# Where the scale of the first weights stands in the start of a fused attention and expert kernel

### Which function is being tuned?

```python
# x: (4, 512, 512), ctx: (4, 512, 512), all f32; quantisation: fp8 with a scale per 1x128 (rows) or 128x128 (ctx) block
x = x + einsum("emk,enk->emn", quant_1x128(layernorm(x)), quant_128x128(ctx))
z = layernorm(x)
probs = softmax(z @ w_router)                      # 128 experts
topk_p, topk_idx = top_k(probs, 4)
topk_w = topk_p / sum(topk_p)
gate, up = z @ w_gate, z @ w_up                    # (T, 8, 256) each
basis = silu(gate) * up
p = amplitudes[..., 0]**2 + amplitudes[..., 1]**2  # (128, 8)
mix = p / sum(p)
mixed = einsum("tek,tki->tei", mix[topk_idx], basis)
out = einsum("teh,te->th", mixed @ w_down, topk_w * expert_scale[topk_idx])
out = out + (silu(z @ shared_w_gate) * (z @ shared_w_up)) @ shared_w_down
result = x + out
```

### Which lines change?

The scale of the first group of weights (router and shared gate and up) is taken after the context chunks on TensorE and after `stats(1)` on VectorE. Chunks and x are turned and kept in the order in which they come. On ScalarE the first two splits stand behind `norm2(0)`, the second and third behind `keep_z32`. `mixes`, the small normalisation of the amplitudes, moves on VectorE from ahead of `attention(0, ...)` to behind `lo_w(0)`. No operation is added or taken away.

```diff
@@ uses1(): order of uses of the second turning bank
-            out = lane("ctx", 0) + lane("w", 0) + [("x", 0)] + lane("w", 1) + [("x", 1)]
+            out = lane("ctx", 0) + [("x", 0)] + lane("w", 0) + lane("w", 1) + [("x", 1)]
@@ ScalarE
             keep_ctx(1)
+            keep_x(0)
             keep_ctx(2)
-            keep_x(0)
             keep_ctx(3)
-            split_w(0)
-            split_w(1)
             norm1(1)
             sum_w(4)
             norm2(0)
+            split_w(0)
+            keep_z32()
+            split_w(1)
             split_w(2)
-            keep_z32()
             sum_w(5)
             sum_w(6)
             silus(0, -1)
@@ TensorE
             turn_ctx(0)
+            turn_ctx(1)
+            turn_x(0)
+            turn_ctx(2)
+            turn_ctx(3)
             flip_w(0)
-            spread_w(0)
-            turn_ctx(1)
-            turn_ctx(2)
-            turn_x(0)
-            turn_ctx(3)
             for kc in range(KC):
                 attend(0, kc)
+            spread_w(0)
             turn_z32()
             route32()
@@ VectorE
             quantise_x(0)
-            lane_chain = lane_w(0)
             mask_ctx(2)
             round_ctx(2)
-            scales_w(lane_chain, 0)
             mask_ctx(3)
             round_ctx(3)
             stats(1)
-            mixes()
+            lane_chain = lane_w(0)
             attention(0, 0, 1, 2, 3)
             stats2(0)
+            scales_w(lane_chain, 0)
+            quantise_x(1)
             lo_w(0)
-            quantise_x(1)
+            mixes()
             lo_w(1)
```

### Where does the old version spend its time?

One profiled execution on the slowest core, in us unless ns is written; L12 is line 12 of the kernel. 1 busy time (PEld: TensorE's weight loads), 2 busy tenths in 40 slices (PEclk: granted clock), 3 DMA queues, 4 the chain that ended last, 5 costly groups with the idle time before them and its releaser, 6 DMA issues.

```text
span 576.5 us, 7855 instructions
## 1 busy us (share of the span) xinstructions
PE 534.0 (93%) x2576; PEld 254.6 (44%) x2576; DVE 395.6 (69%) x1123; ACT 235.6 (41%) x345; POOL 204.2 (35%) x236
## 2 busy tenths in 40 slices
PE   0349999989899999999999999999999999999997
PEld 0124444444344444444444444444444444444445
DVE  6977899898875777768474777776674747463322
ACT  4687886437134242323433342423334333423210
POOL 2541152625713135635414134735314141311111
PEclk9999999999899999999999999999999999999999
DMA  8724431022313213222123121224121311111110
GB/s 301 264 92 146 156 120 28 19 49 62 65 29 95 71 38 92 55 52 47 40 59 106 29 51 42 56 55 56 41 51 28 58 35 28 47 27 38 28 38 18
DMA packets 68184, 39.05 MB, mean 68 GB/s; under 512 B 55216, under 2 KB 55984, under 8 KB 68144
## 3 DMA queue, kind: packets, MB, share of 16 engines
q1 hardware_dynamic: 68144, 38.56, 25.6%
HBM read 21.24 MB, written 4.19 MB: 44 GB/s over the span
## 4 chain that ended last, share of the span: by engine, by line
PE 72%; DVE 8%; issue 3%; POOL 3%; ACT 1%; DMA 0%; SPq 0%; DVEq 0%; POOLq 0%; ACTq 0%
PE up L1029 28%; PE gate L1029 28%; PE even L1059 9%; DVE x L1302 2%; PE odd L1011 2%; DVE gate_up L1519 1%; PE odd L951 1%; PE even L951 1%; DVE part L1394 1%; POOL hid L601 1%; DVE down_lo L1519 1%; POOL rstd L569 1%; ACT down_hi L675 0%; POOL ctx_in L557 0%; DVE hid L1386 0%
## 5 line engine op out<-in xcount | busy, mean ns | idle before, releaser
L1029 PE MATMUL gate<-gate_up,zT_hi 128*128 128x512 f16 x592 | 176.7, 380 | 0.0
L1029 PE MATMUL up<-gate_up,zT_hi 128*128 128x512 f16 x592 | 176.6, 380 | 0.0
L744 ACT ACTIVATE silu<-gate,w_back 128x512 f32<-128x512 f32 x74 | 50.6, 686 | 185.4 <-PE gate L1029 184.8
L1029 PE MATMUL up<-gate_up,zT_lo 128*128 128x512 f16 x296 | 112.7, 381 | 0.0
L1029 PE MATMUL gate<-gate_up,zT_lo 128*128 128x512 f16 x296 | 112.4, 380 | 0.0
L1029 PEld LDWEIGHTS gate<-gate_up,zT_hi 128*128 128x128 f16 x592 | 58.1, 100 | 66.3 <-issue 1.1
L1394 DVE SCALAR_TENSOR_TENSOR part<-up,coef,silu 128x256 f32<-128x256 f32 x126 | 55.0, 478 | 44.3 <-PE up L1029 39.6
L1029 PEld LDWEIGHTS up<-gate_up,zT_hi 128*128 128x128 f16 x592 | 57.1, 98 | 63.3 <-issue 0.3
L604 POOL TENSOR_TENSOR hid<-hid,part 128x256 f32<-128x256 f32 x47 | 34.6, 736 | 134.7 <-DVE part L1394 134.7
L588 POOL TENSOR_TENSOR gain<-var,minus_half 128x1 f32<-128x1 f32 x16 | 9.2, 577 | 132.8 <-DVE neg_mean L1316 132.8
L1029 PEld LDWEIGHTS gate<-gate_up,zT_lo 128*128 128x128 f16 x296 | 29.0, 98 | 35.3 <-issue 0.6
(11 more groups left out here) (211 smaller groups left out, 814.6 us busy)
## 6 DMA issues: line engine op xcount, KB each, us to landing
ctx_in<-in_ctx SPq DMA_DIRECT2D x16, 256.0 KB, 4.1
x_in<-in_x SPq DMA_DIRECT2D x16, 256.0 KB, 2.9
out<-y_out SPq DMA_DIRECT2D x15, 256.0 KB, 2.2
stage<-in_L_ffn_w_gate SPq DMA_DIRECT2D x2, 1024.0 KB, 7.6
stage<-in_L_ffn_w_up SPq DMA_DIRECT2D x2, 1024.0 KB, 5.0
stage<-in_L_ffn_shared_w_gate SPq DMA_DIRECT2D x1, 1024.0 KB, 7.8
stage<-in_L_ffn_shared_w_up SPq DMA_DIRECT2D x1, 1024.0 KB, 9.0
ctx_qT<-in_L_ffn_w_up SPq DMA_DIRECT2D x1, 1024.0 KB, 12.2
```

The costliest lines, as they stand in the source:

```text
L744: nc.scalar.activation(silu[:, k % 2, :], gate_ps[k % 2][:], ACT.Silu, scale=w_back[:, n:n + 1] if t else 1.0 / LN_GAIN).then_inc(silu_don ...
L1029: mm = nc.tensor.matmul(ps[:], zT[a][:, t % 2, kc, :], wgu[:, n - 1 + i, w, kc, :], start=(m == 0), stop=(m == 3 * KC - 1))
```

### How fast was the old version?

| what | value |
| --- | --- |
| median of 3 runs | 579.39 us (577.07 to 580.02) |
| span of the profiled execution | 576.5 us |
| TensorE busy | 534.0 us (93%) |
| VectorE busy | 395.6 us (69%) |
| ScalarE busy | 235.6 us (41%) |
| GpSimd busy | 204.2 us (35%) |
| TensorE busy in 20 to 30, 30 to 40, 40 to 50, 50 to 70 us | 3.98, 3.38, 9.32, 19.75 us |
| ScalarE busy in the same stretches | 4.64, 7.84, 6.72, 18.77 us |
| VectorE busy in the same stretches | 9.44, 9.38, 6.72, 16.01 us |
| granted TensorE clock in each of them | 1.00 |
| ScalarE, `sum_w` of one 128x2048 chunk | 1.90 us and 0.19 us to read the sum |
| ScalarE, loading the table for silu | 1.28 us |

### What was predicted before the run?

TensorE, busy 93% of the span, was taken as the bound; its dense part starting near 46.1 instead of 48.27 us is 2.2 us earlier, of which 2.1 us came off, giving 577.3 us, range 574.8 to 579.8 us.

### Faster or slower?

About level: a run takes 0.32% less time than it did.

The changed kernel takes 577.38 us (median of 20 runs, 575.16 to 578.49), the kernel before 579.36 us in the same comparison (20 runs, 576.12 to 580.71). The ratio is 0.9968 with a 95% interval of 0.9956 to 0.998: 1.2 to 2.5 us less.

A forecast was written before the change was run, and what follows sets the result against it.

The forecast's parts named there:

- Attention 1.6 us earlier: Tile 0's attention, and z with it, was to start some 1.6 us earlier, near 27.0 us.
- GpSimd's gain step, 0.4 us: GpSimd's gain step, ahead of tile 0's f32 products, was to win perhaps 0.4 us.
- The copy of z, 0.6 us: On ScalarE the copy of the turned z, with only the small router split ahead, was to win another 0.6 us.
- Products 2.7 us earlier: Tile 0's f32 products on TensorE were to start about 2.7 us earlier.
- 1.5 us of idle time for x of tile 1: TensorE, ready near 44.6 us, was to idle 1.5 us for ScalarE's copy of x, ending near 46.1 us.
- The forecast 46.1 us for that matmul: Tile 1's first attention matmul, where the dense part starts, was to begin near 46.1 instead of 48.27 us.
- The way to the slower side: Late shared-gate split makes ScalarE and VectorE fall behind up to 90 us: 4 us cost, 581.3 us; slower chance 0.09.

The follow-up runs named there:

- the three edits: Changed kernel with x of tile 1 turned early, the third weight group's lane steps moved ahead of attention, and z of tile 3 early: 573.86 us, ratio 0.9928.
- four: On top of the three edits, the weighting of tile 2's second product pair put ahead of the last two context masks: 573.95 us, ratio 0.9923.

### Why was the prediction right, and which of its steps were not?

**The time.** Forecast were 577.3 us and no change beyond 0.5%, with 2.1 us gained; measured were 577.38 us and a ratio of 0.9968 (0.9956 to 0.998), 1.2 to 2.5 us gained. The main cause is what was forecast: tile 0's own products start earlier, because the small steps of the first weights' scale and of the mixes no longer stand ahead of the context chunks and the attention, and because the copy of the turned z no longer waits behind a 2.0 us split on ScalarE. Counted from the moment at which the context scales are known, the router products of tile 0 start at 26.62 instead of 28.33 us, 1.71 us earlier, in both traces of either kernel. Behind the router of tile 2 the two kernels need the same 471.4 us at equal mean clock. The sizes of several steps on the way were wrong all the same.

**Attention 1.6 us earlier: too much.** Counted from the context scales it starts 0.71 us earlier (17.49 against 18.20 us). The forecast took off 1.36 us and another 0.1 us for the steps of the weights' scale ahead of the last two context chunks and 1.18 us for the mixes, and put 0.8 us back for the scale steps behind the chunks. (These terms add up to 1.8 us, not to the 1.6 us that it gave.) The term that was mis-sized most is the first: the last chunk was rounded only 0.55 us earlier (at 15.37 instead of 15.92 us), because VectorE's steps meet GpSimd's rounding of x (19.48 to 22.21 us in the trace before, 18.37 to 21.15 us after). VectorE's timeline of the kernel before and then of the changed kernel:

```profile
19.98 0.79 DVE L1502 TENSOR_SCALAR lane_diag<-ident,lane_unit 3x3 f32<-3x3 f32 x1
...
21.12 1.38 DVE L1227 TENSOR_SCALAR ctx_m<-ctx_m 128x512 f32<-128x512 f32 x1
22.54 0.69 DVE L1248 TENSOR_TENSOR ctx_in<-ctx_in,ctx_m 128x512 f32<-128x512 f32 x1
```

```profile
18.66 1.37 DVE L1227 TENSOR_SCALAR ctx_m<-ctx_m 128x512 f32<-128x512 f32 x1
20.07 1.63 DVE L1248 TENSOR_TENSOR ctx_in<-ctx_in,ctx_m 128x512 f32<-128x512 f32 x1
...
26.43 0.22 DVE L1502 TENSOR_SCALAR lane_diag<-ident,lane_unit 3x3 f32<-3x3 f32 x1
```

One wide step of the chunk is slow in both kernels; a second now takes 1.63 instead of 0.69 us, and these 0.94 us are what the forecast left out. Of the 1.36 us that it took off, 0.57 were themselves such a wait (a 3x3 step took 0.79 us beside GpSimd and 0.22 us away from it). That the stretch is paid for by waiting was shown by putting 1.26 us of row statistics into it: attention came only 0.34 us later. The rest closes the sum: the scale steps came back as 0.87 us, the mixes' 1.18 us went, and attention now waits 0.16 us for its first matmul, so 0.55 - 0.87 + 1.18 - 0.16 = 0.70 us.

The mixes' full price held only because both moves were made. With the mixes alone moved in the old kernel attention gained 0.16 us, since the first attention matmul ended at 28.36 us anyhow, 0.35 us ahead of the end of the mixes. With the mixes alone put back in the new one it lost 0.93 us and started at 18.42 us, later than in the kernel before.

**GpSimd's gain step, 0.4 us: right.** It took 1.00 us while VectorE wrote the router's low half and takes 0.56 us in the new order.

**The copy of z, 0.6 us: right.** Moving that copy alone in the old kernel brought the router products 0.56 us forward. Putting the split of the shared gate back ahead of it in the new one put them 1.18 us back, and the kernel took 579.43 us. With the 0.71 and 0.44 us above, these 0.56 us make up the 1.71 us.

**Products 2.7 us earlier, then 1.5 us of idle time for x of tile 1: each too large.** The gain was 1.71 us. The wait for the copy of x was 0.68 us before and 0.83 us in the first trace after, 0.68 us in the second, and 1.11 us in the trace of a kernel whose start has the same order: it is longer the sooner TensorE's clock rises in the first gate products and TensorE comes to the copy. The dense part, from the first attention matmul of tile 1 on, began 1.26 us earlier in the first pair of traces, and only 0.54 us earlier in the second, where the clock rose later in the changed kernel (its first gate products took 5.68 against 4.48 us); the forecast was 2.2. The forecast 46.1 us for that matmul looks confirmed by the 45.90 us of the trace, but 1.11 us of that comes from a last context chunk that landed earlier, at a point that the change does not touch. An error of about 0.9 us in the attention was covered by luck of the load in the trace, and in the median by the width of the interval.

**How much the change is worth** is therefore 1.3 to 1.7 us by the traces: 1.26 us where the clock rose early in both, up to 1.75 us if the first gate products are taken off (88.45 us in the second trace of the changed kernel against 90.20 us in that of the kernel before, up to the router of tile 2). The difference of the medians is 1.98 us. These agree within the interval; the runs don't settle it closer. With two traces of each kernel it is not shown either that the late rise is as frequent in both.

**The way to the slower side did not happen.** It said that ScalarE and VectorE would fall behind up to 90 us and tile 1 would wait. TensorE is busy 19.75 of 20 us from 50 to 70 us and 19.99 from 70 to 90 us, as before.

**What was left.** The same traces held a larger loss that neither kernel touches: at 144 us TensorE waits 3.8 us for z of tile 3, which stands behind the next batch's context chunks on ScalarE, VectorE and the DMA queue. With z of tile 3 put first the kernel takes 574.61 us, and with x of tile 1 turned early and the steps of a later weights' scale moved as well 573.86 us, a ratio of 0.9928 (0.9903 to 0.9954) to the kernel before.

### What carries over to other kernels?

A step ahead of a wait is worth its length only if it ends last there: read the neighbour that ends second, since the gain stops at it (here it ended 0.35 us ahead of the end of 1.18 us of mixes, and moving these alone gained 0.16 us), and two moves that hide behind each other have to be priced together. Before two traces are compared, look for the last moment that the change can't have touched, and count from there. When another engine's steps hold VectorE up, work that doesn't meet them is nearly free in that place.

### What did the hardware show that was not expected?

- The rise to the upper clock level does not come at a fixed place. Tile 0's first gate products, the same eight matmuls, took 4.45 to 5.68 us in ten traces of kernels that differ little, 0.85 us apiece ahead of the rise and 0.43 us behind it, and 4.75 and 5.68 us in two traces of the changed kernel itself. The granted clock of those stretches reads 1.00 all the same, so there the lengths of the matmuls tell the level, not that column. The Trainium skill, in "TensorE: Matmul & The Clock Gate", section "What's actually happening", says that the number of slow matmuls at the start of one kernel differs from run to run; the traces agree.
- After a 3.8 us wait of TensorE the granted clock fell to 0.50 in all eleven traces of kernels with that wait, and it cost one of two amounts only: summed over 140 to 160 us, 1.7 us of full clock were lacking in the four traces whose mean clock is 0.997, and 3.4 us in the seven whose mean clock is 0.994. The single stretches differ (0.66 to 0.90 from 140 to 150 us) because the fall also begins at another moment each time; in the kernel before it begins behind 148 us, more than 1 us after the wait was over, and with x of tile 1 turned early behind 143 us, within the wait. Twice the shortfall makes the tail 0.7 to 1.4 us longer.
- This sorts the times. In one comparison the kernel before took 577.0, 578.1 and 580.1 us on average at a mean clock of 1.000, 0.997 and 0.994 (3, 17 and 14 runs), and the changed kernel 576.7 and 578.4 us at the last two (5 and 6 runs; the one run at 1.000 took 574.5): 1.4 and 1.8 us less at equal clock.
- A wait of 2.5 us can be followed by the same fall: with z of tile 3 moved alone 4 of 6 runs had 1.000, the others 0.996 and 0.997, and the trace shows the clock at 0.50 behind 150 us. With the three edits 5 of 7 runs had 1.000, and with four, where the wait is 2.0 us, only 2 of 6; none of these 19 had 0.994, against 40 of 98 runs of the kernel before over four comparisons. The longer fall was not seen with the shorter waits; the shorter fall was, and what decides it in one execution stays open.
- The landing of the first loads wandered by 1.7 us between executions (context scales at 9.31 to 11.05 us), nearly as much as the whole change is worth.
